# Moving the row weighing and the small node products of a two-layer graph attention kernel from ScalarE to VectorE

## What was changed

VectorE weighs all 14 slots, in parts of 5, 5 and 4, and makes `old_part` and `own_part` with one instruction each; ScalarE keeps the exponentials, the copies and the GELU. A node range that would end past the last node begins at N - 128 instead. With ranges that overlap, the shift from a range to the next can be any number of rows, so `heir` becomes a full 128 x 128 matrix; padding, the store of padded activations and the tail behind the loop go.

```diff
-    PARTS = [(0, 4), (4, 7), (7, 10), (10, SLOTS)]
-    DVE_PARTS = 3
+    PARTS = [(0, 5), (5, 10), (10, SLOTS)]
...
# sync, layer 1
-                            sp.dma_start(x_row[u][:], x[bass.ds(clamp, P), :]).then_inc(s["x2_landed"][u], 16)
+                            sp.dma_start(x_row[u][:], x[bass.ds(base, P), :]).then_inc(s["x2_landed"][u], 16)
...
-            sp.wait_ge(act_stored, (rounds_ + 1) * (16 * NB) + 32)
-            sp.dma_start(tail_a[:], act_pad[N - P:N, :]).then_inc(tail_landed, 16)
-            sp.dma_start(tail_x[:], x[N - P:N, :]).then_inc(tail_landed, 16)
-            sp.wait_ge(tail_ready, 1)
             sp.wait_ge(stored, (rounds_ + 1) * (2 * NB * 16) + 16)
-            sp.dma_start(out[N - P:N, :], tail_y[:]).then_inc(tail_stored, 16)
...
# scalar
-            def weigh_last(t):
-                t0, t1 = PARTS[DVE_PARTS]
-                act.wait_ge(s["w_ready"], t.done(0))
-                for j in range(t0, t1):
-                    for h in range(H):
-                        last = nc.scalar.activation(G4[t.u][:, j, h, 0:C], G4[t.u][:, j, h, 0:C], ACT.Copy,
-                                                    scale=G4[t.u][:, j, h, C:C + 1])
-                last.then_inc(s["act_weighted"], 1)
...
             def shares(t):
                 nc.scalar.activation(share[:], node_d[:], ACT.Exp).then_inc(s["share_ready"], 1)
-                for h in range(H):
-                    last = nc.scalar.activation(old_part[:, h, :], bank[5][:, h * HW:h * HW + C + 1], ACT.Copy, scale=share[:, 1, h:h + 1])
-                last.then_inc(s["old_part_ready"], 1)
-                for h in range(H):
-                    last = nc.scalar.activation(own_part[:, h, :], self_row[t.u][:, h * HW:h * HW + C], ACT.Copy, scale=share[:, 0, h:h + 1])
-                last.then_inc(s["own_part_ready"], 1)
...
# scalar, layer 1
-                    act.wait_ge(act_stored, t.r * (NB * 16) + t.at * 16 + 32)
-                    act.dma_start(out[bass.ds(clamp, P), :], y_out[:]).then_inc(stored, 16)
-                    act.dma_start(act_pad[bass.ds(base, P), :], act_o[t.half][:]).then_inc(act_stored, 16)
+                    act.dma_start(out[bass.ds(base, P), :], y_out[:]).then_inc(stored, 16)
...
# vector, node_means
+                dve.wait_ge(s["share_ready"], t.done(0))
+                nc.vector.tensor_tensor(old_part[:], old[:, :, 0:C + 1], wide(share[:, 1], 2, C + 1), ALU.mult).then_inc(s["old_part_ready"], 1)
+                nc.vector.tensor_tensor(own_part[:], self_row[t.u][:].rearrange("p (h c) -> p h c", h=H)[:, :, 0:C], wide(share[:, 0], 2, C), ALU.mult
+                                        ).then_inc(s["own_part_ready"], 1)
...
-                nc.vector.tensor_scalar(heir[:, 0:1], node_f[:], steps[:, F_HEIR, bass.ds(t.k, 1)], None, ALU.is_equal).then_inc(s["heir_ready"], 1)
+                nc.vector.tensor_scalar(heir[:], iota_f[:], steps[:, F_HEIR, bass.ds(t.k, 1)], node_f[:, 0:1], ALU.add, ALU.is_equal).then_inc(s["heir_ready"], 1)
...
# tensor
-                pe.wait_ge(s["act_weighted"] if part == DVE_PARTS else s["weighted"][part], t.done(0))
+                pe.wait_ge(s["weighted"][part], t.done(0))
...
-                    sum_up(now, 3)
                     hand_over(now)
```

More of the change, by code:

```diff
@@ L45, in two_layer_graph_attention @@
     HALF_STEPS = STEPS // 2
-    NPAD = N + P
     CAP = 20000.0
     LEAST = 1.0e-30
-    PARTS = [(0, 4), (4, 7), (7, 10), (10, SLOTS)]
-    DVE_PARTS = 3
+    PARTS = [(0, 5), (5, 10), (10, SLOTS)]
     assert CHUNKS == FULL + 1 and CHUNKS % NB == 0 and CHUNKS < P and D == HC and KC == 2 and N < CAP
@@ L68, in dram @@
             return nc.dram_tensor(name, shape, dt, kind="Internal").ap()
-        table = [dram("table0", [NPAD, ROW], F32), dram("table1", [NPAD, ROW], F32)]
+        table = [dram("table0", [N, ROW], F32), dram("table1", [N, ROW], F32)]
         E_DST, E_FIRST, E_LAST, E_TURN, E_SRC = range(5)
@@ L75, in two_layer_graph_attention @@
         marks = dram("marks", [CHUNKS + 1, 4 * P], F32)
-        act_pad = dram("act_pad", [NPAD, D], F32)
         bank = [ctx.enter_context(nc.psum_tensor(f"bank{i}", [P, 512], F32)) for i in range(8)]
@@ L96, in two_layer_graph_attention @@
         eps = sb("eps", [P, 1])
-        zero = sb("zero", [P, ROW])
         w_in = sb("w_in", [P, 2, KC, D])
@@ L124, in two_layer_graph_attention @@
         until = sb("until", [HALF_STEPS, 2])
[L125 to L129, removed]
+        F_BASE, F_HEIR, F_CHUNK = range(3)
+        field = sb("field", [HALF_STEPS, 3, 2])
+        steps = sb("steps", [P, 3, 2 * STEPS])
+        T_CHUNK, T_BASE = range(2)
+        steps_i = sb("steps_i", [P, 2, 2 * STEPS], I32)
         quads_f = sb("quads_f", [P, 1])
@@ L196, in two_layer_graph_attention @@
         heir = sb("heir", [P, P])
+        no_heir = sb("no_heir", [P, 1])
         act_o = [sb(f"act_o{k}", [P, D]) for k in range(2)]
@@ L200, in two_layer_graph_attention @@
         y_out = sb("y_out", [P, D])
-        tail_a = sb("tail_a", [P, D])
-        tail_x = sb("tail_x", [P, D])
-        tail_y = sb("tail_y", [P, D])
         pad_ready, const_ready, cast_ready = sem("pad_ready"), sem("const_ready"), sem("cast_ready")
@@ L214, in two_layer_graph_attention @@
         stores_begun, carries_begun = sem("stores_begun"), sem("carries_begun")
-        zero_stored = sem("zero_stored")
-        tail_landed, tail_ready, tail_stored = sem("tail_landed"), sem("tail_ready"), sem("tail_stored")
         x_landed = [sem(f"x_landed{b}") for b in range(XB)]
@@ L235, in two_layer_graph_attention @@
                      "carryT_done of_node_ready known_ready reach_ready reached_ready max_ready pre_ready logit_ready fall_ready "
-                     "w_ready wmax_ready act_weighted sum_done weight1_ready weightr_ready mmax_ready absent_ready emax_ready total_max_ready "
+                     "w_ready wmax_ready sum_done weight1_ready weightr_ready mmax_ready absent_ready emax_ready total_max_ready "
                      "self_z_ready old_z_ready max_z_ready node_l_ready node_d_ready no_old_ready old_max_ready least_max_ready share_ready old_part_ready own_part_ready "
@@ L240, in two_layer_graph_attention @@
         s = {n: sem(n) for n in step_sems}
-        s["weighted"] = [sem(f"weighted{k}") for k in range(DVE_PARTS)]
+        s["weighted"] = [sem(f"weighted{k}") for k in range(len(PARTS))]
         for n in "edge_landed mark_landed self_landed x2_landed landed".split():
@@ L244, in two_layer_graph_attention @@
         s["dst_landed"] = [sem(f"dst_landed{k}") for k in range(2)]
-        stored, act_stored = sem("stored"), sem("act_stored")
+        stored = sem("stored")
         from_one = [normed, hnT_done, rows_done, hnT_copied, rows_copied]
@@ L336, in _ @@
                 nc.sync.sem_inc(each, NB)
-            nc.sync.sem_inc(act_stored, 32)
             nc.sync.sem_inc(stored, 16)
@@ L354, in _ @@
                         chunk = sp.value_load(steps_i[0:1, T_CHUNK, bass.ds(t.k, 1)], min_val=0, max_val=CHUNKS)
-                        base = sp.value_load(steps_i[0:1, T_BASE, bass.ds(t.k, 1)], min_val=0, max_val=N)
+                        base = sp.value_load(steps_i[0:1, T_BASE, bass.ds(t.k, 1)], min_val=0, max_val=N - P)
                         sp.wait_ge(s["reach_ready"], t.done(4))
@@ L370, in _ @@
                         if L == 1:
-                            clamp = sp.value_load(steps_i[0:1, T_CLAMP, bass.ds(t.k, 1)], min_val=0, max_val=N - P)
                             sp.wait_ge(s["y_ready"], r * NB + u + 1)
                             nc.sync.sem_inc(loads_begun, 1)
-                            sp.dma_start(x_row[u][:], x[bass.ds(clamp, P), :]).then_inc(s["x2_landed"][u], 16)
+                            sp.dma_start(x_row[u][:], x[bass.ds(base, P), :]).then_inc(s["x2_landed"][u], 16)
                             sp.wait_ge(stored, (rounds_ + 1) * (16 * NB) + 16)
                         else:
-                            sp.wait_ge(zero_stored, 16)
                             sp.wait_ge(rows_stored[0], 16 * (GROUPS // 2 + 2))
@@ L382, in _ @@
                         sp.dma_start(self_row[u][:], table[L][bass.ds(base, P), :]).then_inc(s["self_landed"][u], 16)
-            sp.wait_ge(act_stored, (rounds_ + 1) * (16 * NB) + 32)
-            nc.sync.sem_inc(loads_begun, 1)
-            sp.dma_start(tail_a[:], act_pad[N - P:N, :]).then_inc(tail_landed, 16)
-            sp.dma_start(tail_x[:], x[N - P:N, :]).then_inc(tail_landed, 16)
-            sp.wait_ge(tail_ready, 1)
             sp.wait_ge(stored, (rounds_ + 1) * (2 * NB * 16) + 16)
             nc.sync.sem_inc(loads_begun, 1)
-            sp.dma_start(out[N - P:N, :], tail_y[:]).then_inc(tail_stored, 16)
-            sp.wait_ge(tail_stored, 16)
         @block.gpsimd
@@ L419, in _ @@
             link(nc.gpsimd.memset(base_f[:], 0.0))
-            link(nc.gpsimd.memset(base_f[0:1, CHUNKS:CR], float(N)))
```

(57 more changed lines are left out.)

## The computation

```python
h = relu(layernorm(x))
for W, a_s, a_d, b in layers:                      # 2 layers
    h = (h @ W).reshape(n, 4, 64)
    e = leaky_relu((h*a_s).sum(-1)[src] + (h*a_d).sum(-1)[dst], 0.2)   # self loops added
    ex = exp(e - segment_max(e, dst)[dst])
    alpha = ex / segment_sum(ex, dst)[dst]
    h = gelu(segment_sum(h[src] * alpha[:, :, None], dst).reshape(n, 256) + b)
return x + h
```

## Where the time went without the edit

| | before |
|---|---|
| median of 3 runs | 5285.19 us (5243.29 to 5315.4) |
| the profiled execution | 5304.61 us |
| its span | 5302.8 us |
| VectorE (DVE) busy | 3466.2 us, 65% |
| GpSimd (POOL) busy | 3353.1 us, 63% |
| TensorE (PE) busy | 2795.3 us, 53% |
| ScalarE (ACT) busy | 2232.7 us, 42%, 6943 instructions |
| DMA | 662.83 MB, mean 125 GB/s |

### One profiled run, no edit

One profiled execution on the slowest core, in us unless ns is written; L12 is line 12 of the kernel. 1 busy time (PEld: TensorE's weight loads), 2 busy tenths in 40 slices (PEclk: granted clock), 3 DMA queues, 4 the chain that ended last, 5 costly groups with the idle time before them and its releaser, 6 DMA issues. The chain is left out here.

```text
span 5302.8 us, 63241 instructions
## 1 busy us (share of the span) xinstructions
PE 2795.3 (53%) x9790; PEld 1897.0 (36%) x9790; DVE 3466.2 (65%) x12389; ACT 2232.7 (42%) x6943; POOL 3353.1 (63%) x3189
## 2 busy tenths in 40 slices
PE   6455455555555555555545555455545445454555
PEld 5333343334333333333323333233323333332333
DVE  5466666666666676766647666676657666676766
ACT  4244444444444444444433444344434344343434
POOL 3476666676666666666646666666656666666664
PEclk9777777777777777777767677677767777777777
DMA  6444444444444444444434444444444444444443
GB/s 213 124 123 119 115 121 121 120 122 119 124 116 123 119 124 117 124 121 116 120 92 120 136 126 133 122 132 130 133 118 131 125 124 132 125 132 126 134 131 96
DMA packets 342319, 662.83 MB, mean 125 GB/s; under 512 B 99106, under 2 KB 211530, under 8 KB 341914
## 3 DMA queue, kind: packets, MB, share of 16 engines
q0 software_dynamic: 151056, 429.17, 30.5%
q1 hardware_dynamic: 128952, 172.16, 10.7%
q10 hardware_dynamic: 62018, 59.05, 3.3%
HBM read 597.44 MB, written 62.65 MB: 124 GB/s over the span
## 5 line engine op out<-in xcount | busy, mean ns | idle before, releaser
L505 POOL DMA_INDIRECT rows_all<-table,edge x3136 | 3311.9, 1056 | 1888.1 <-issue 1410.2
L1142 PE MATMUL bank<-rows_all,onehot 128*128 128x264 f32 x6272 | 1943.2, 463 | 37.2 <-remote 18.1
L1142 PEld LDWEIGHTS bank<-rows_all,onehot 128*128 128x128 f32 x6272 | 1402.6, 234 | 386.4 <-issue 110.6
L1116 PE MATMUL bank<-onehotT,logit_p 128*128 128x448 bf16 x896 | 368.6, 565 | 1179.1 <-issue 813.4
L576 ACT ACTIVATE rows_all<-rows_all 128x64 f32<-128x64 f32 x3584 | 876.7, 333 | 9.8 <-issue 9.0
L871 DVE TENSOR_TENSOR rows_all<-rows_all 128x768 f32<-128x768 f32 (+1 forms) x672 | 694.1, 1033 | 0.0
L1152 PE MATMUL bank<-total,heir 128*128 128x264 f32 x448 | 184.1, 498 | 933.4 <-DVE heir L994 517.1
L1116 PEld LDWEIGHTS bank<-onehotT,logit_p 128*128 128x128 bf16 x896 | 96.8, 127 | 1385.2 <-issue 1212.1
L612 ACT ACT_TABLE_LOAD x224 | 287.4, 1283 | 529.1 <-issue 420.6
L589 ACT ACTIVATE share<-node_d 128x8 f32<-128x8 f32 x224 | 46.7, 209 | 1030.7 <-DVE node_d L954 657.6
L893 DVE TENSOR_TENSOR onehot<-iota_f,dloc 128x1792 f32<-128x1792 f32 x224 | 453.8, 2026 | 12.7 <-remote 12.7
(11 more groups left out here) (165 smaller groups left out, 3534.9 us busy)
## 6 DMA issues: line engine op xcount, KB each, us to landing
dst_b<-dst_row SPq DMA_DIRECT2D x224, 448.0 KB
rows_all<-table,edge POOLq DMA_INDIRECT x3136
self_row<-table SPq DMA_DIRECT2D x224, 132.0 KB
table<-row ACTq DMA_DIRECT2D x113, 132.0 KB
x_row<-in_x_dram SPq DMA_DIRECT2D x112, 128.0 KB
out_dram<-y_out ACTq DMA_DIRECT2D x112, 128.0 KB
act_pad<-act_o ACTq DMA_DIRECT2D x112, 128.0 KB
table<-row ACTq DMA_DIRECT2D x24, 528.0 KB, 3.8
```

The source lines that it names most:

```text
L505: nc.gpsimd.indirect_dma_start(out=G[u][:, j, :], out_offset=None, in_=table[L][0:N, :], in_offset=bass.IndirectOffsetOnAxis(ap=index[:, j ...
L1116: last = nc.tensor.matmul(bank[0][:, 0:SLOTS * SQ], logit_p[:, q * P:(q + 1) * P], of[:, q], start=(q == 0), stop=(q == QUADS - 1))
L1142: last = nc.tensor.matmul(bank[3 + t.half][:, 0:ROW], onehot[t.half][:, j, :], G[t.u][:, j, :], start=(j == 0), stop=(j == SLOTS - 1))
```

## Measured

The edit saved 2.4% of the run time.

| | before | after |
|---|---|---|
| median of 10 runs each | 5283.52 us (5237.05 to 5316.43) | 5141.29 us (5119.37 to 5192.94) |
| ratio, 95% interval | | 0.9761 (0.9706 to 0.9815) |
| span of the profiled execution | 5302.8 us | 5112.2 us |
| VectorE idle (span less busy) | 1836.6 us | 1239.1 us |

What follows compares the result with a forecast made beforehand. VectorE's in-order stream was taken as the bound: 2.0 us more per step, 450 us in all, of which 250 us would show, less some 10 us given back, made 5,530 us likeliest, range 5,290 to 5,740.

Steps and rivals of the forecast that it cites:

- The bound: Both layers' 22.2 us step: VectorE's in-order stream, busy 67%, sets the time; relieving ScalarE gets no credit.
- The share that would pass: Of 450 us more work on VectorE, a little over half, 250 us, shows in the kernel's time.
- The sum of the work: VectorE, per step: weighing 1.10 us more, old and own parts 0.84, `heir` perhaps 0.1; 2.0 us, 450 in all.
- The turn of the loop: VectorE's idle time before 23 first instructions of a turn, 110.7 us in the stretch read, stays.
- The ranges: Last store without its tail and the dropped store of activations give back some 10 us.
- The way to the other side: VectorE's unexplained idle time absorbs all 2.0 us; 24 fewer ScalarE instructions per step take 0.7 more: 5,130 us; faster chance 0.14.

Runs made afterwards that it cites:

- before, 20 increments: Kernel before with 20 semaphore increments at the head of VectorE's program, moving its loop bodies: 5383.35 us (0.9972) in series 1, 5282.96 us (0.9978) in series 3.
- after, 60 increments: Kernel after with 60 semaphore increments at the head of VectorE's program, so both layers' loop bodies are fetched at each turn: 5371.33 us, 0.9964 of before.
- after, 45 increments: Kernel after with 45 semaphore increments at the head of VectorE's program, so the fetch returns in layer 1 alone: 5150.86 us, 0.9708 of before.

## Afterwards

### Why the prediction was wrong

The change made the kernel 2.4% faster (ratio 0.9761). Taken step by step on one chip, from 5,292 us, the kernel before with VectorE's code in another place took 5,283 us (a difference that can't be told from none), the move of the weighing and the parts to VectorE 5,243 us, and the new node ranges on top, which make the change whole, 5,148 us. So the main cause has two halves: VectorE's 456 us of new work fitted into time in which it had been idle, and 95 of the 144 us came with the ranges, nearly all in layer 1, whose turn of four steps went from 89.8 to 85.7 us, while layer 0 gained nothing.

- **The bound was misread; this is the step that failed.** The prediction took VectorE's in-order stream as the bound, because it showed no idle time at two places, before the copy of the gathered values and before the sum with the old parts. Those two zeros, read in a stretch of layer 0, only say which waits VectorE does not have there; over the whole kernel it did wait for gathered rows, 53 us before and 99 after. It was idle 1,837 us of 5,303, and that idle time was slack: it fell by 597 us while 407 us of busy time came in. The scan of the runs, for one, waited 276 us before and 116 after. When the work moved alone, VectorE was busy 160 us longer in 2,000 us of layer 0, GpSimd still issued as many gathers in them (1,257 and 1,261), and layer 0's turns took the same time (2,302 and 2,305 us; in a second series of runs 2,372 and 2,371).
- **The share that would pass was a guess.** The sum let a little over half of 450 us pass. In the step by step runs less than none passed (40 us faster than with the code moved, by four runs); in another series, a slower one, where the kernel before took 5,397 us, the kernel with the move alone took 5,458 us, 75 us more than with the code moved. So against the kernel with its code moved the move changes the time by -0.8% or +1.4%, by the series, and why the two differ is not settled.
- **The sum of the work was right.** 450 us forecast, 456 measured: the weighing 694 to 933 us, the two parts 188 us, the full `heir` 30 us.
- **The turn of the loop did not stay.** The prediction kept VectorE's wait before the first instruction of each turn. It went from 199 to 4 us, because the change moved VectorE's code: the loop bodies are no longer fetched anew (286 instruction packets, 23 after). Yet that was no gain either: the kernel before without the fetch took 0.9972 and 0.9978 of its time in two series, and the kernel after with the fetch put back in layer 1 alone took 0.9708 of the kernel before, against 0.9726 without. 194 us of waiting removed, 9 to 14 us gained: this idle time was slack too.
- **The ranges were priced at 10 us, and brought 95.** The prediction counted the tail and the bytes, not the waits. In layer 1 ScalarE's list puts a GELU behind the two stores of an earlier step, of the results and of padded activations, and behind the waits that these need; its idle time ahead of the GELU's table load was 408 us in 2,000, and 136 without the padded stores; VectorE's residual sum behind it waited 38 and then 0 us. That these waits are the gain is argued from the trace, not shown: the trace puts only 71 of the 408 us down to a store, and the ranges alone, with ScalarE still weighing, took that wait away too (112 us) in the slower series, where that kernel was 0.8% slower than with the code moved.
- **The two parts are coupled, and the sum added them.** In the slower series too the ranges saved time on top of the move, 87 us (5,458 to 5,371, with the fetch at the turn back in), and cost 43 us without it; the move alone cost 75 us there, and both together saved 12. The coupling is shown in that one series; what makes it is open.
- **The way to the other side** was named, but put to 24 fewer instructions on ScalarE and at 5,130 us with a chance of 0.14. The time came out near it, by luck: of its two halves the first (VectorE's idle time takes all the new work) is what happened, and the rest of the gain came mostly from the ranges, which it did not count.

What the bound is instead no run settles. GpSimd's gathers are a candidate: they and the gaps between them (`issue`) fill 4,722 of 5,303 us before and 4,787 of 5,112 after, and their wait for edge records fell from 400 to 225 us, a fall of 176 us beside the 191 us that the kernel gained between these executions. But with the move alone it fell as well, from 403 to 265 us, and the kernel gained 21 us in the executions compared.

What ends VectorE's largest wait is open as well. `reach`, the sum whose only semaphore is that of two small TensorE transposes, waited 465 us before and 478 after, and 375 to 635 us in the experiments; the trace names no instruction that released most of it. In one of these waits of the kernel before, the transposes stand in the trace at 527.3 us (the ends of TensorE's instructions are modelled there), and `reach` began at 544.8, after 14.35 us of idle time, 2.9 us behind the last of a row of gathers that GpSimd had issued one each 1.25 us. Whether the gathers hold such a signal up, no run tested.

### What to carry to other kernels

An engine that is busy two thirds of a pipelined loop and idle the rest is not the bound because some of its waits are zero: ask what a microsecond more on it would delay, and take its idle time as slack until a run that adds or removes some there says otherwise. Stores in an engine's list (here two that stood ahead of each GELU) deserve a term for the waits that they may bring, not only for their bytes. When several things change at once, run the steps one after the other in one series, and the parts by themselves too: here two parts that each cost time alone saved time together, and the same kernel against the same reference came out at 0.988 in one series and 1.012 in another.

### What the runs showed of the hardware

VectorE's loop body is fetched anew at every turn or never, by its place. Instructions came in packets of 8 KB (2.34 MB in 286), about five per turn in the bad case. Counted in the traces from branch to branch, the bodies of layers 0 and 1 have 314 and 326 instructions with ScalarE weighing, 326 and 338 with VectorE weighing. Take blocks of 128 instructions: bodies that lay over three of them were not fetched again, those that lay over four were. With one start of the blocks this comes out for both bodies of all eight kernels tried, and of the lengths from 60 to 399 only blocks of 125 to 129 instructions do it:

| kernel | blocks, layers 0 and 1 | instruction packets | idle before a step's first instruction, all 224 steps, us |
|---|---|---|---|
| before | 4 and 4 | 286 | 198.9 |
| before, 20 increments | 3 and 3 | 26 | 4.5 |
| after | 3 and 3 | 23 | 4.4 |
| after, 60 increments | 4 and 4 | 283 | 185.8 |
| after, 45 increments | 3 and 4 | 153 | 79.1 |

The Trainium skill, "Runtime: NRT & Kernel Launch", section "Instruction fetch mechanics", says that a taken branch whose target is not in the buffer's window forces a fetch ahead of execution. The traces agree, with 2.9 us from branch to target against 0.3. The same section of the Trainium skill gives 32 KiB for 512 instructions, 64 bytes each, and at that size a packet of 8 KB holds the 128 that the traces ask for. It also gives blocks of 16 KiB, two to a buffer; blocks of 256 instructions account for at most 14 of the 16 bodies, wherever they start, so here the packets of 8 KB are what counts.
